# Two graph attention layers: logits by fp32 transposes of masked source scores instead of bf16 parts

## The edit

Layer 1's source scores are added to the mask on VectorE, as a 128 x 512 fp32 tile with the source in the partitions; four fp32 transposes turn it into PSUM; the target score comes in as the per-partition bias of Prelu, one instruction per head. Layer 2 does the same with one tile, its add being on GpSimd. The bf16 parts, rows and factors are gone. The cast of x to its high part moves from ScalarE to GpSimd. The power for the deviations is taken for two graphs at once, with the epsilon added by VectorE. Layer 2's logits have a PSUM bank of their own. The order of work in the step is new on every engine, and a graph goes through in fewer steps.

```diff
+            def mask_scores1(g):                      # VectorE
+                source = ps_xl[:, :, HH * F:HH * F + HH].unsqueeze(3).broadcast_to([P, HG, HH, P])
+                every_head = mask[:, g % MR].unsqueeze(1).unsqueeze(1).broadcast_to([P, HG, HH, P])
+                dve.wait_ge(mask_done, g + 1)
+                dve.wait_ge(xl_made, g + 1)
+                nc.vector.tensor_tensor(masked1[:, g % 2].rearrange("p (j h) n -> p j h n", j=HG), source, every_head,
+                                        ALU.add).then_inc(masked1_done, 1)
-            def src_pairs(g):
...
-            def scores(g):
...
+            def mask_scores2(g):                      # GpSimd
+                pool.wait_ge(xl2_done, g + 1)
+                nc.gpsimd.tensor_scalar(masked2[:, g % 2], mask[:, g % MR], xl2[:, g % 3, DO:DO + 1], 0.0,
+                                        ALU.add, ALU.add).then_inc(masked2_done, 1)
-            def split_scores(g):
...
+            def high_x(g):                            # GpSimd, was ScalarE
+                pool.wait_ge(xT_in[g // PAIR % (RING // PAIR)], 16 * (g // RING + 1))
+                nc.gpsimd.tensor_copy(xT_hi[:, g % RING], xT_sb[:, g % RING]).then_inc(x_hi_done, 1)
+            def deviations(q):
+                pair = slice(q * PAIR % RR, q * PAIR % RR + PAIR)
+                pool.wait_ge(vareps_done, q + 1)
+                nc.gpsimd.tensor_tensor(rstd[:, pair], vareps[:, pair], minus_half[:], ALU.pow).then_inc(rstd_done, 1)
+            def logits1(g):                           # TensorE
+                after(pe, lrelu1_done, g)
+                pe.wait_ge(masked1_done, g + 1)
+                for h in range(H):
+                    last = nc.tensor.transpose(ps_z1[:, h, :], masked1[:, g % 2, h], ident[:])
+                last.then_inc(z1_made, 1)
+            def logits2(g):
...
+                after(pe, lrelu2_done, g)
+                pe.wait_ge(masked2_done, g + 1)
+                nc.tensor.transpose(ps_z2[:, 0:P], masked2[:, g % 2], ident[:]).then_inc(z2_made, 1)
-            def rows_transpose(g):
-            def mask1(g):
-            def pairs1(g):
-            def pairs2(g):
...
             def leaky1(g):                            # ScalarE
+                act.wait_ge(xl_done, g + 1)
                 act.wait_ge(z1_made, g + 1)
-                nc.scalar.activation(lrelu1[:, g % 3], ps_z1[:, :, :], ACT.Prelu, alpha=NEG_SLOPE).then_inc(lrelu1_done, 1)
+                for h in range(H):
+                    target = HH * F + HH + h % HH
+                    last = nc.scalar.activation(lrelu1[:, g % 3, h], ps_z1[:, h, :], ACT.Prelu,
+                                                bias=xl[:, g % LR, h // HH, target:target + 1], alpha=NEG_SLOPE)
+                last.then_inc(lrelu1_done, 1)
```

More of the change, by code:

```diff
@@ L37, in gat_block_program @@
     NS = 2 * H
-    SPLIT = 3
-    Q = 32
-    assert SPLIT * H <= Q
     W2C = DO + 2
     RING = 8
-    XR = 5
     LR = 8
-    Z2_COL = 384
-    STORE = 13
+    RR = 8
+    STORE = 12
     MR = 12
@@ L67, in gat_block_program @@
         w2_lo = sb("w2_lo", [P, H, W2C], F32R)
-        bias1 = sb("bias1", [P, HG, HH * F])
+        bias1 = sb("bias1", [P, HG, GW])
         bias2 = sb("bias2", [P, W2C])
@@ L76, in gat_block_program @@
         ident = sb("ident", [P, P])
[L77 to L85, removed]
+        masked_all = sb("masked_all", [P, P])
+        mask_table = sb("mask_table", [P, P])
+        minus_half = sb("minus_half", [P, PAIR])
         minus_one = sb("minus_one", [P, 1])
@@ L91, in gat_block_program @@
         adj_sb = sb("adj_sb", [P, RING, P], I32)
-        no_edge = sb("no_edge", [P, MR, P], BF16)
-        xT_hi = sb("xT_hi", [P, XR, KC, P], F32R)
-        xT_lo = sb("xT_lo", [P, XR, KC, P], F32R)
+        mask = sb("mask", [P, MR, P], BF16)
+        xT_hi = sb("xT_hi", [P, RING, KC, P], F32R)
+        xT_lo = sb("xT_lo", [P, RING, KC, P], F32R)
         xl = sb("xl", [P, LR, HG, GW])
[L96 to L102, removed]
+        masked1 = sb("masked1", [P, 2, H, P])
+        masked2 = sb("masked2", [P, 2, P])
         lrelu1 = sb("lrelu1", [P, 3, H, P])
@@ L106, in gat_block_program @@
         den1 = sb("den1", [P, 2, H])
-        rden1 = sb("rden1", [P, 2, H])
-        attn1 = sb("attn1", [P, 2, H, P])
+        rden1 = sb("rden1", [P, 3, H])
+        attn1 = sb("attn1", [P, 3, H, P])
         attn1T = sb("attn1T", [P, 2, H, P])
@@ L120, in gat_block_program @@
         prob2T = sb("prob2T", [P, 2, P])
-        resid = sb("resid", [P, 4, D])
+        resid = sb("resid", [P, RR, D])
         stats = sb("stats", [P, 2, 6])
-        meanvar = sb("meanvar", [P, 4, 2])
-        vareps = sb("vareps", [P, 2])
-        rstd = sb("rstd", [P, 4])
+        meanvar = sb("meanvar", [P, RR, 2])
+        vareps = sb("vareps", [P, RR])
+        rstd = sb("rstd", [P, RR])
         y_sb = sb("y_sb", [P, 4, D])
-        ps_small = psum("ps_small", [P, 512])
+        ps_z2 = psum("ps_z2", [P, 512])
         ps_xl = psum("ps_xl", [P, HG, 512])
@@ L185, in gat_block_program @@
         mask_done = sem("mask_done")
-        scores_done = sem("scores_done")
         xl_done = sem("xl_done")
-        src_pairs_done = sem("src_pairs_done")
+        masked1_done = sem("masked1_done")
         max1_done = sem("max1_done")
@@ L197, in gat_block_program @@
         meanvar_done = sem("meanvar_done")
+        vareps_done = sem("vareps_done")
         y_done = sem("y_done")
-        rest_done = sem("rest_done")
-        mid_done = sem("mid_done")
-        parts_done = sem("parts_done")
+        x_hi_done = sem("x_hi_done")
+        x_lo_done = sem("x_lo_done")
         attn1_done = sem("attn1_done")
-        x_lo_done = sem("x_lo_done")
         h_lo_done = sem("h_lo_done")
-        vareps_done = sem("vareps_done")
+        masked2_done = sem("masked2_done")
         rstd_done = sem("rstd_done")
-        FIRST, STEPS = -3, B + STORE
+        FIRST, STEPS = -2, B + STORE
         def live(g):
@@ L243, in step @@
                     load_adj(t // PAIR + 3)
-                if t % PAIR == 0 and live(t - 6):
-                    load_x((t - 6) // PAIR)
+                if t % PAIR == 0 and live(t - 4):
+                    load_x((t - 4) // PAIR)
                 if (t - STORE) % PAIR == PAIR - 1 and live(t - STORE):
@@ L277, in normalise @@
             def normalise(g):
-                b = g % 2
                 pool.wait_ge(rden1_done, g + 1)
                 for h in range(H):
-                    last = nc.gpsimd.tensor_scalar(attn1[:, b, h], prob1[:, b, h], rden1[:, b, h:h + 1], 1.0, ALU.mult, ALU.mult)
+                    last = nc.gpsimd.tensor_scalar(attn1[:, g % 3, h], prob1[:, g % 2, h], rden1[:, g % 3, h:h + 1], 1.0, ALU.mult, ALU.mult)
                 last.then_inc(attn1_done, 1)
-            def split_scores(g):
[L286 to L296, removed]
@@ L310, in step @@
             def step(t):
-                if live(t):
-                    split_x(t)
+                if live(t + 1):
+                    low_x(t + 1)
+                if live(t - 4):
+                    normalise(t - 4)
+                if (t - 9) % PAIR == PAIR - 1 and live(t - 9):
+                    deviations((t - 9) // PAIR)
+                if live(t + 2):
+                    high_x(t + 2)
+                if live(t - 6):
+                    low_h(t - 6)
                 if 2 <= t < 2 + H:
@@ L318, in step @@
                     low_w2(slice(0, H), slice(DO, W2C))
[L319 to L326, removed]
+                if live(t - 7):
+                    mask_scores2(t - 7)
             nc.gpsimd.memset(ones[:], 1.0).then_inc(consts_ready, 1)
-            nc.gpsimd.memset(edge_limit[:], 0.0).then_inc(consts_ready, 1)
-            pool.wait_ge(consts_ready, 2)
+            nc.gpsimd.memset(masked_all[:], MASKED).then_inc(consts_ready, 1)
+            nc.gpsimd.memset(minus_one[:], -1.0).then_inc(consts_ready, 1)
+            nc.gpsimd.memset(minus_half[:], -0.5).then_inc(consts_ready, 1)
+            pool.wait_ge(consts_ready, 4)
             nc.gpsimd.affine_select(out=ident[:], in_=ones[:], compare_op=ALU.is_equal, fill=0.0, base=0,
                                     pattern=[[-1, P]], channel_multiplier=1).then_inc(consts_ready, 1)
-            nc.gpsimd.affine_select(out=edge_limit[:], in_=edge_limit[:], compare_op=ALU.not_equal, fill=-3e38, base=0,
+            nc.gpsimd.affine_select(out=mask_table[:], in_=masked_all[:], compare_op=ALU.not_equal, fill=0.0, base=0,
                                     pattern=[[-1, P]], channel_multiplier=1).then_inc(consts_ready, 1)
[L335 to L340, removed]
+            for t in range(FIRST, 0):
+                step(t)
             pool.wait_ge(w1_hi_ready, 1)
@@ L344, in _ @@
                                     w1_hi[:, KC - 1, HG - 1, 0:HH * F].bitcast(F32), ALU.subtract).then_inc(w1_ready, 1)
-            for t in range(FIRST, STEPS):
+            for t in range(0, STEPS):
```

(190 more changed lines are left out.)

74 lines of the change are left out of this document (6 added, 68 removed).

## The program it belongs to

```python
def gat_layer(x, mask, W, a_src, a_dst, bias, concat):
    xl = (x @ W).reshape(B, N, H, F)
    asrc = jnp.einsum('bnhf,hf->bnh', xl, a_src)
    adst = jnp.einsum('bnhf,hf->bnh', xl, a_dst)
    e = jax.nn.leaky_relu(asrc[:, :, None, :] + adst[:, None, :, :], NEG_SLOPE)
    e = jnp.where(mask[..., None], e, NEG_INF)
    attn = jax.nn.softmax(e, axis=1)          # over the sources
    out = jnp.einsum('bsdh,bshf->bdhf', attn, xl)
    ...                                       # heads side by side, or their mean
    return out + bias

mask = (adj > 0) | jnp.eye(N, dtype=bool)[None]
h = jax.nn.elu(gat_layer(x, mask, W1, att_src1, att_dst1, b1, concat=True))
h = gat_layer(h, mask, W2, att_src2, att_dst2, b2, concat=False)
out = layernorm(x + h)                        # all fp32
```

## Baseline

| | |
|---|---|
| time, median of 3 runs | 388.19 us (386.83 to 388.69) |
| the profiled execution | 388.14 us, span 386.3 us |
| busy PE, ACT, POOL, DVE | 364.2, 344.3, 329.0, 322.9 us |
| chain that ended last | PE 88%, ACT 4%, DVE 4% |
| granted TensorE clock, mean | 0.994 |
| layer 2's broadcast product, L706 | 128 matmuls, 24.9 us |
| Prelu of layer 1, L365 (128x512) | 64, mean 574 ns |
| copy of rows, L392 and L396 | 64 each, mean 258 and 239 ns |
| cast of x on ACT, L361 | 64, mean 397 ns |
| score pieces on POOL, L292, L294, L296 | 64 each, mean 222, 208 and 273 ns |
| deviations on POOL, L267 and L269 | 64 each, mean 256 and 550 ns |
| longest wait in sum | DVE L501 for ACT L406, 37.1 us |

### Its profile

How to read it: one execution, slowest core, us unless ns; L and a number is a source line. 1 busy time by engine, 2 the same in 40 slices (tenths; PEclk the granted TensorE clock), 3 DMA queues, 4 the chain that set the end, 5 groups by cost and what they waited for, 6 DMA issues and landing times.

```text
span 386.3 us, 9378 instructions
## 1 busy us (share of the span) xinstructions
PE 364.2 (94%) x2863; PEld 347.3 (90%) x2904; DVE 322.9 (84%) x997; ACT 344.3 (89%) x1220; POOL 329.0 (85%) x787
## 2 busy tenths in 40 slices
PE   4759999999999999999999999999999999999992
PEld 3639999999999999999999999999999999997881
DVE  5596778898889888988898889888988898887765
ACT  2369999999999999999999999999999999999961
POOL 3379989998999999999999989999899889987862
PEclk9999999999999999999999999999999999999997
DMA  7423222232233222222322222222232111111011
GB/s 264 170 70 110 70 68 51 76 95 74 94 95 98 67 80 75 98 81 84 97 97 71 70 81 97 88 78 98 95 91 76 55 56 59 54 56 54 30 41 70
DMA packets 19858, 32.21 MB, mean 83 GB/s; under 512 B 2272, under 2 KB 6880, under 8 KB 19808
## 3 DMA queue, kind: packets, MB, share of 16 engines
q1 hardware_dynamic: 19104, 30.42, 24.4%
q10 hardware_dynamic: 704, 1.18, 0.9%
HBM read 23.20 MB, written 8.39 MB: 82 GB/s over the span
## 4 chain that ended last, share of the span: by engine, by line
PE 88%; ACT 4%; DVE 4%; DMA 1%; issue 1%; POOL 0%; POOLq 0%; ACTq 0%; DVEq 0%
PE ps_xl L631 24%; PE ps_xl L659 24%; PE ps_u L680 14%; PE ps_l L655 7%; PE ps_pT L625 7%; PE ps_xl L706 4%; PE ps_l L687 2%; PE ps_z L700 2%; PE ps_z L693 2%; DMA w<-in_W_dram 1%; ACT prob L369 1%; DVE xl L479 1%; DVE prod L461 1%; PE ps_xl L707 1%; PE ps_small L651 1%
## 5 line engine op out<-in xcount | busy, mean ns | idle before, releaser
L369 ACT ACTIVATE prob<-lrelu,negmax 128x128 f32<-128x128 f32 x256 | 99.5, 389 | 0.0
L303 POOL TENSOR_TENSOR hT_lo<-hT,hT_hi 128x256 fp32r<-128x256 f32 x128 | 90.6, 729 | 5.5 <-ACT hT_hi L374 3.9
L282 POOL TENSOR_SCALAR attn<-prob,rden 128x128 f32<-128x128 f32 x256 | 91.6, 374 | 0.0
L501 DVE SCALAR_TENSOR_TENSOR hT<-expu,ps_u 128x512 f32<-128x512 f32 x64 | 44.1, 688 | 37.4 <-ACT expu L406 37.1
L680 PE MATMUL ps_u<-attn1T,xl 128*128 128x128 f32 x512 | 67.4, 275 | 0.0
L680 PEld LDWEIGHTS ps_u<-attn1T,xl 128*128 128x128 f32 x512 | 63.0, 191 | 0.3
L659 PE MATMUL ps_xl<-w_hi,hT_hi 128*128 128x258 f32 x256 | 52.6, 327 | 0.6 <-ACT lrelu L356 0.5
L274 POOL TENSOR_TENSOR xT_lo<-xT_sb,xT_hi 128x256 fp32r<-128x256 f32 x64 | 52.3, 817 | 0.0
L631 PE MATMUL ps_xl<-w_hi,xT_lo 128*128 128x260 f32 x256 | 51.9, 325 | 0.0
L631 PE MATMUL ps_xl<-w_hi,xT_hi 128*128 128x260 f32 x256 | 42.8, 290 | 7.5 <-DVE xl L479 6.5
L369 ACT ACTIVATION_READ_ACCUMULATOR prob<-lrelu,negmax 128x1 f32 x256 | 47.7, 186 | 0.0
(11 more groups left out here) (87 smaller groups left out, 928.3 us busy)
## 6 DMA issues: line engine op xcount, KB each, us to landing
xT_sb<-in_xT_dram SPq DMA_DIRECT2D x32, 256.0 KB, 2.6
x_sb<-in_x_dram SPq DMA_DIRECT2D x32, 256.0 KB, 2.8
out_dram<-y_sb SPq DMA_DIRECT2D x32, 256.0 KB, 2.1
adj_sb<-in_adj_dram SPq DMA_DIRECT2D x32, 128.0 KB, 2.3
w1T<-in_W1T_dram SPq DMA_DIRECT2D x1, 512.0 KB, 4.0
w<-in_W_dram ACTq DMA_DIRECT2D x1, 512.0 KB, 5.7
w<-in_W_dram SPq DMA_DIRECT2D x1, 512.0 KB, 7.7
att_all<-in_att_b_dram ACTq DMA_DIRECT2D x1, 384.0 KB, 8.7
```

The lines of the kernel that those rows point to most:

```text
L282: last = nc.gpsimd.tensor_scalar(attn1[:, b, h], prob1[:, b, h], rden1[:, b, h:h + 1], 1.0, ALU.mult, ALU.mult)
L303: last = nc.gpsimd.tensor_tensor(hT_lo[:, g % 2, heads], hT[:, g % 2, heads], hT_hi[:, g % 2, heads].bitcast(F32), ALU.subtract)
L369: return nc.scalar.activation(prob1[:, b, h], lrelu1[:, g % 3, h], ACT.Exp, bias=negmax1[:, b, h:h + 1], accum_out=den1[:, b, h:h + 1])
L501: nc.vector.scalar_tensor_tensor(hT[:, b], expu[:, b], 1.0, ps_u[:, :, :], ALU.min, ALU.max).then_inc(hT_done, 1)
```

## On the chip

The kernel now needs 44.5% more time.

The changed kernel takes 559.83 us (median of 4 runs, 558.0 to 564.16) against 388.4 us before: 1.445 times as long (95% interval 1.439 to 1.450). The forecast was 376 us. The profiled execution has a span of 562.4 us.

What follows compares the result with a forecast made beforehand. TensorE was taken to bound the steady part, at 5.50 us a graph. 388.2 us less 11.5 (TensorE) and 1.5 (fill and drain) gave 375, plus 1 us for new waits: 376 us, range 369 to 386.

Steps and rivals of the forecast that it cites:

- TensorE's gain: TensorE, per graph: 0.75 us go, five fp32 transposes of 0.57 come; net 0.18 us, 64 times: 11.5 us.
- 388.2 - 11.5 - 1.5 = 375: Whole kernel: time before, less TensorE's 11.5 us, less 1 to 2 us from fewer stages in fill and drain.
- 1 us for new waits: Whole kernel: allowance on top of 375 us, giving 376 us.
- The other side: Whole kernel: more hand-overs in one step make it slower, about 397 us; slower had a chance of 0.11.
- a ring of 5.75 us a graph: GpSimd's slow cast (0.8 us) plus waits, or VectorE's add before the logit transposes, sets the step: about 397 us.
- the feared 817: GpSimd's cast of x: put under the 817 ns of the subtraction of the same size.
- the mask pass: VectorE: one pass over 512 elements, about 0.67 us, replaces pair product and two small copies; 0.3 less.
- the 0.11 us each: TensorE's fp32 transposes: about 0.11 us apart, so five take 0.57 us with the last one's latency.
- ScalarE's busy time: ScalarE, per graph: loses about 1.3 us, gains four Prelus about 0.27 us apart; 0.2 less.
- the level end of what was forecast: GpSimd, per graph: loses 1.2 us, gains the cast of x and layer 2's work; between 0.3 us less and level.
- the masked scores of layer 2: GpSimd's added work for layer 2: 0.37 us.

## Afterwards

### Why the prediction was wrong

**The main cause.** GpSimd takes the power for a pair's deviations in the same step in which VectorE, at the very end of its order, makes the variances for it, and GpSimd has work behind it that TensorE needs early in that step. The order of VectorE's step (residual, ELU, maxima, moments, mask pass, variances), then that of GpSimd's (power, cast of x, low part of h), then TensorE's work up to the residual of the next pair close to a ring. It takes 17.07 us for two graphs, where TensorE has 10.64 us of work at full clock. With only the power one step later, every instruction kept, the kernel took 376.25 us instead of 559.83. So this one place costs 183.6 us, and the change without it is 3.3% faster than the kernel before (388.8 us in those rounds).

**How the 183.6 us divide.** With TensorE's wait of 3.27 us filled by products that nobody uses, the clock was 0.989 instead of 0.823 and the time 516.87 us. So 141 us (516.87 less 376.25) are the ring at full clock, about 30 pairs of 15.48 - 10.64 = 4.84 us, and 43 us are the clock: after a wait TensorE ran 6.3 us at 0.51, the level of 1.2 GHz. The Trainium skill says in "TensorE: Matmul & The Clock Gate", section "HAM oscillation — how this bites in real kernels", that idle gaps of TensorE that recur can send it back to the low clock each time; the two runs agree with it. The low clock costs 1.59 us a pair (17.07 less 15.48), less than the 3.1 us that its own window suggests (half of 6.3). At full clock TensorE has to wait in that stretch for the attention, which GpSimd makes right after the low part of h: from that low part to the transposes of the attention it takes 2.94 us at full clock and 3.16 at the low one, against 1.59 us with the power one step later.

**The step that failed.** The prediction summed each engine's work per graph and subtracted TensorE's gain from the time before: "So 388.2 - 11.5 - 1.5 = 375 if nothing stalls; I allow 1 us for new waits". That 1 us for waits was the failure: the same term measured 184 us. The sum of an engine's work is a lower bound only; a step can't be shorter than its longest ring of hand-overs. For the new order I had no row at all, since the trace was of the old one, but the order itself was in the diff: one can follow each item's source on the other engines and ask whether it is made in the same step and how late in that engine's order. The power fails this test: its source, the variances, comes last in VectorE's step, and it is itself third of six items in GpSimd's, ahead of the low part of h that TensorE needs early.

**The other side, named but not found.** The prediction did say that a shorter order puts more hand-overs in one step, and named GpSimd with a slow cast, or VectorE's mask pass, as a ring of 5.75 us a graph, 397 us. (By its own way of counting, 388.2 + 64 x 0.25 - 1.5, that would be 403.) The kind was right. The place was not: the cast measured 404 ns, half of the feared 817, and the mask pass 662 ns, as I had put it. The size was off by more: the ring that closed spans two steps and lets TensorE's clock fall, and at 17.07 us a pair, 8.5 a graph, it was 3.2 us a graph longer than TensorE's work, not a few tenths.

**What was right.** TensorE's gain of 0.18 us a graph: early in the changed kernel, before the first power, a step took 5.32 us against 5.50. With the ring opened by the power one step later, the two steps from 199.78 to 210.41 us took 10.63 us, and the whole kernel took 376.25 us where 376 was forecast. The transposes of four heads started 0.44 us ahead of the next work, the 0.11 us each that I took from the old ones. ScalarE's busy time fell from 344.3 to 327.4 us there, VectorE's from 322.9 to 310.4. GpSimd's went from 329.0 to 327.6, the level end of what was forecast, by two errors that cancel: the masked scores of layer 2 took 724 ns and not 0.37 us, and the cast 404 ns where up to 817 had been allowed.

**What the doses showed.** VectorE's variances made one pass of 0.57 us earlier gave 520.1 us: TensorE's wait fell from 3.28 to 2.87 us, 12 us in all, and the mean clock rose from 0.83 to 0.931. If the 43 us that the clock cost are shared out by the clock, this rise is worth about 27 us, an estimate; with the 12 it makes 39 of the 39.7 us gained. Moving the cast of x back to ScalarE, behind its copy of the transposed probabilities, gave 671.8 us: a second ring, this time in every step, with 111.1 us of new waiting on TensorE. Both support that places in the order decide here and not amounts of work. The Trainium skill says in "PSUM — Partial Sum Buffer", section "Engine vs sequencer instructions", that the queues of ScalarE, VectorE and GpSimd are strictly first in, first out; that is what the trace of the changed kernel shows, as GpSimd stood 7.2 us at the power, until 245.33, while the input of the low part of h, two items behind it, had been ready since 238.57.

### What to carry to other kernels

In a kernel where every engine runs its own fixed order of steps, a sum of work per engine forecasts the time only after each hand-over has been followed through the orders: an item whose source is made late in another engine's step must not stand ahead of items that others need early. Work that is needed late, here a power for the layer norm, belongs a step later or at a place where nothing urgent stands behind it. A wait on TensorE can cost more than its length when the clock falls after it (here 43 us of the 183.6), so waits like the 3.27 us here are to be found first.

### What the hardware showed that I had not expected

- After a wait of 3.27 us TensorE was granted 0.51 of its clock for 6.3 us, and so pair after pair (mean clock 0.80 from 300 to 400 us); with 0.42 us of wait in the same place it stayed at 1.00.
- On GpSimd a 128x128 add with a bf16 mask as input and fp32 result took 726 ns, a 128x128 multiply from fp32 to fp32 378 ns (both one instruction with scalar operands). Whether the input's type or the operation is the cause was not tested.
- The power on GpSimd took 720 ns for two columns and 550 ns for one, so that pairing saved 190 ns a graph, not the half (275 ns) that I had assumed.
- The cast of 128x256 from fp32 to fp32r took 404 ns on GpSimd, about as long as the 397 ns on ScalarE.
